# Absolute sums of the weights on ScalarE, the softmax tail at the end of each query tile, and two load buffers in the layer norm

### What does this kernel compute?

```python
def _weight_quant(w):
    scale = jnp.clip(jnp.mean(jnp.abs(w)), EPS, None)      # one number for each weight
    wq = jnp.clip(jnp.round(w / scale), -1.0, 1.0) * scale
...
def _bitlinear(x, w):
    return jnp.einsum('...i,oi->...o', _act_quant(x), _weight_quant(w))
...
x = x + _L0_attn_ref(_layernorm(x, axis=-1), Wq, bq, Wk, bk, Wv, bv, Wo, bo)   # 16 heads of 128
x = x + _L0_ffn_ref(_layernorm(x, axis=-1), w_gate, w_up, w_down)              # 2048 -> 8192 -> 2048
```

### What does the change do?

It has three parts. The layer norm's second pass loads into two buffers where it had four. The sums of |w| go to ScalarE (Abs with an accumulated sum, and a second small activation that adds to the accumulator), and the chunks are dealt out otherwise: six at the end of each head, four for each block of the output projection as before, and two for each block of the rounding, after which the closing sums now stand. In attention the pending matmuls are drained at the end of every query tile, and its tail is run there at once.

```diff
@@ -245,7 +245,7 @@
         t_fq = sb0("t_fq", [128, 1], F32)
         t_Ahi = sb0("t_Ahi", [128, 2048], F32)
         t_Alo = sb0("t_Alo", [128, 2048], F32)
-        xb = [sb0(f"p1_x{i}", [128, D], F32) for i in range(4)]
+        xb = [sb0(f"p1_x{i}", [128, D], F32) for i in range(2)]
         dump = sb0("p1_dump", [128, D], F32)
         NLN = OWN // 128 + S // 128
         lnsA = sb0("p1_lnsA", [128, NLN], F32)
@@ -282,7 +282,7 @@
 
         xin = [dm["x0"], dm["x1"]]
         sto = [dm["st0"], dm["st1"]]
-        rel = [(sS, 0)] * 4
+        rel = [(sS, 0), (sS, 0)]
         relo = [(sS, 0), (sS, 0)]
         ln_jobs = []
         if upto >= 1:
@@ -324,23 +324,19 @@
             vop("tensor_tensor", lnM[:], lnM[:], lnV[:], ALU.mult)
             vop("tensor_scalar", lnM[:], lnM[:], -1.0, None, ALU.mult)
             chain = (sV, sV.v)
-            wait(Y, (dm["x0"], dm["x0"].v), (dm["x1"], dm["x1"].v))
-            xinB = [dm["x0"], dm["kv0"], dm["x1"], dm["kv1"]]
             for i, (lsrc, ldst, tb) in enumerate(ln_jobs):
-                sl = i % 4
-                ring = Y
-                wait(ring, rel[sl])
-                dm_t = xinB[sl]
-                dm_t.inc(ring.dma_start(xb[sl][:], lsrc.ap()[tb * 128:(tb + 1) * 128, :]), 16)
-                so = i % 2
-                wait(Sc, (dm_t, dm_t.v), chain, relo[so])
-                sop("activation", lnb[so][:], xb[sl][:], AF.Identity,
+                sl = i % 2
+                wait(Y, rel[sl])
+                dm_t = xin[sl]
+                dm_t.inc(Y.dma_start(xb[sl][:], lsrc.ap()[tb * 128:(tb + 1) * 128, :]), 16)
+                wait(Sc, (dm_t, dm_t.v), chain, relo[sl])
+                sop("activation", lnb[sl][:], xb[sl][:], AF.Identity,
                     bias=lnM[:, i:i + 1], scale=lnV[:, i:i + 1])
                 rel[sl] = (sS, sS.v)
                 wait(Sc, (sS, sS.v))
-                dmo = sto[so]
-                dmo.inc(Sc.dma_start(ldst.ap()[tb * 128:(tb + 1) * 128, :], lnb[so][:]), 16)
-                relo[so] = (dmo, dmo.v)
+                dmo = sto[sl]
+                dmo.inc(Sc.dma_start(ldst.ap()[tb * 128:(tb + 1) * 128, :], lnb[sl][:]), 16)
+                relo[sl] = (dmo, dmo.v)
 
         tok_sin = [(sS, 0)]
         tok_ang = [(sV, 0)]
@@ -555,6 +551,7 @@
     p4as = ExitStack()
     sba = lambda name, shape, dt: p4as.enter_context(nc.sbuf_tensor(name, shape, dt))
     wa_tile = [sba(f"wa_t{i}", [128, 2048], F32) for i in range(2)]
+    wa_dump = sba("wa_dump", [128, 2048], F32)
     wa_acc = [sba(f"wa_acc{i}", [128, 1], F32) for i in range(3)]
     wa_tmp = sba("wa_tmp", [128, 1], F32)
     wa_tot = sba("wa_tot", [1, 1], F32)
@@ -569,16 +566,16 @@
         sem = [dm["wa0"], dm["wa1"]][slw]
         wait(G, wa_state["rel"][slw])
         sem.inc(G.dma_start(wa_tile[slw][:, :W], wd.ap()[r0:r0 + 128, c0:c0 + W]), 16)
-        toks = [(sem, sem.v), (sV, sV.v)]
+        toks = [(sem, sem.v)]
         if wa_state["first"]:
             toks.append((sG, sG.v))
             wa_state["first"] = False
-        wait(V, *toks)
-        vop("tensor_reduce", wa_tmp[:], wa_tile[slw][:, :W], AX.X, ALU.add,
-            apply_absolute_value=True)
-        wa_state["rel"][slw] = (sV, sV.v)
-        wait(V, (sV, sV.v))
-        vop("tensor_tensor", wa_acc[mi][:], wa_acc[mi][:], wa_tmp[:], ALU.add)
+        wait(Sc, *toks)
+        sop("activation", wa_dump[:, :W], wa_tile[slw][:, :W], AF.Abs,
+            accum_out=wa_tmp[:])
+        wa_state["rel"][slw] = (sS, sS.v)
+        sop("activation", wa_acc[mi][:], wa_tmp[:], AF.Identity,
+            bias=wa_acc[mi][:], scale=1.0)
 
     wa_items = []
     for mi, (wdt, Rr, Cc) in enumerate([(d_wgT, D, DF), (d_wuT, D, DF),
@@ -596,7 +593,7 @@
     def wa_epilogue():
         for mi, (Rr, Cc) in enumerate([(D, DF), (D, DF), (DF, D)]):
             b_swn, b_tau, b_invtau = wstats[mi]
-            wait(T, prel[5], (sS, sS.v), (sV, sV.v))
+            wait(T, prel[5], (sS, sS.v))
             top("matmul", pb[5][0:1, 0:1], wa_acc[mi][:], g_ones_col[:],
                 start=True, stop=True)
             wait(Sc, (sT, sT.v))
@@ -672,8 +669,6 @@
 
         load_head(0)
         Erel = [(sS, 0)] * NEB
-        pending2 = []
-        eitems = []
         ctxrel = [(dm["c0"], 0), (dm["c1"], 0)]
         csem = [dm["c0"], dm["c1"]]
         nbrel = [(sV, 0)]
@@ -750,7 +745,7 @@
             SCB = [0, 1, 4]
 
             def drain(pend, first_sum):
-                pkb, pt, etok = pend[0] if isinstance(pend[0], tuple) else pend
+                pkb, pt, etok = pend
                 eb = pkb % NEB
                 K_t = 8 * (pt + 1)
                 wait(T, etok, wv)
@@ -765,6 +760,7 @@
                     start=(pkb == 0), stop=(pkb == K_t - 1))
                 Erel[eb] = (sT, sT.v)
 
+            pending2 = []
             for t in range(4):
                 K_t = 8 * (t + 1)
                 for kb in range(K_t):
@@ -774,11 +770,9 @@
                         kTb[sl][:, kb * 128:(kb + 1) * 128],
                         qTb[sl][:, t * 512:(t + 1) * 512], start=True, stop=True)
                     qk_tok = sT.v
-                    if kb >= 3 and eitems:
-                        eitems.pop(0)()
                     while len(pending2) >= 3:
                         p_ = pending2.pop(0)
-                        drain(p_, p_[1])
+                        drain(p_, p_[0] == 0)
                     eb = kb % NEB
                     wait(Sc, (sT, qk_tok), Erel[eb], negB_tok)
                     sop("activation", Eb[eb][:], pb[bank][:], AF.Exp,
@@ -791,43 +785,30 @@
                         vop("tensor_tensor", Eb[eb][:], Eb[eb][:],
                             masks[:, (t * 8 + j) * 512:(t * 8 + j + 1) * 512], ALU.mult)
                         etok = (sV, sV.v)
-                    pending2.append(((kb, t, etok), kb == 0))
-                def mk_epi(h, t, cb):
-                    def e1():
-                        wait(V, (sT, sT.v), (sV, sV.v))
-                        vop("reciprocal", invr[:], p2S[0:1, :])
-                        p2rel[0] = (sV, sV.v)
-                    def e2():
-                        wait(T, p2Arel[0], (sV, sV.v))
-                        top("matmul", p2A[:], g_ones_row[:], invr[:],
-                            start=True, stop=True)
-                    def e3():
-                        wait(Sc, (sT, sT.v))
-                        sop("activation", bcb[:], p2A[:], AF.Identity)
-                        p2Arel[0] = (sS, sS.v)
-                    def e4():
-                        wait(V, (sS, sS.v), ctxrel[cb])
-                        vop("tensor_tensor", ctxb[cb][:], pb[2 + t % 2][:],
-                            bcb[:], ALU.mult)
-                        prel[2 + t % 2] = (sV, sV.v)
-                        wait(Sc, (sV, sV.v))
-                        csem[cb].inc(Sc.dma_start(
-                            d_ctxT.ap()[h * 128:(h + 1) * 128,
-                                        t * 512:(t + 1) * 512], ctxb[cb][:]), 16)
-                        ctxrel[cb] = (csem[cb], csem[cb].v)
-                    return [e1, e2, e3, e4]
-                if t == 3:
-                    while pending2:
-                        p_ = pending2.pop(0)
-                        drain(p_, p_[1])
-                eitems.extend(mk_epi(h, t, t % 2))
-                wa_feed(2)
+                    pending2.append((kb, t, etok))
+                while pending2:
+                    p_ = pending2.pop(0)
+                    drain(p_, p_[0] == 0)
+                avdone = (sT, sT.v)
+                wait(V, avdone, (sV, sV.v))
+                vop("reciprocal", invr[:], p2S[0:1, :])
+                p2rel[0] = (sV, sV.v)
+                wait(T, p2Arel[0], (sV, sV.v))
+                top("matmul", p2A[:], g_ones_row[:], invr[:], start=True, stop=True)
+                wait(Sc, (sT, sT.v))
+                sop("activation", bcb[:], p2A[:], AF.Identity)
+                p2Arel[0] = (sS, sS.v)
+                cb = t % 2
+                wait(V, (sS, sS.v), ctxrel[cb])
+                vop("tensor_tensor", ctxb[cb][:], pb[2 + t % 2][:], bcb[:], ALU.mult)
+                prel[2 + t % 2] = (sV, sV.v)
+                wait(Sc, (sV, sV.v))
+                csem[cb].inc(Sc.dma_start(
+                    d_ctxT.ap()[h * 128:(h + 1) * 128, t * 512:(t + 1) * 512],
+                    ctxb[cb][:]), 16)
+                ctxrel[cb] = (csem[cb], csem[cb].v)
             hrel[sl] = (sT, sT.v)
-        while pending2:
-            p_ = pending2.pop(0)
-            drain(p_, p_[1])
-        while eitems:
-            eitems.pop(0)()
+            wa_feed(6)
         barrier_all()
 
     if upto == 3:
@@ -906,8 +887,6 @@
             vop("tensor_reduce", sw_[3][:, tb:tb + 1], x1b[sl][:], AX.X, ALU.min)
             x1rel[sl] = [(x1sem[sl], x1sem[sl].v), (sS, sS.v), (sV, sV.v)]
             wa_feed(4)
-        wa_feed(len(wa_items))
-        wa_epilogue()
         wait(V, (sV, sV.v), (sS, sS.v))
```

(3 more changed lines are left out.)

### What does the profiler show before the change?

How to read it: one execution, slowest core, us unless ns; L and a number is a source line. 1 busy time by engine, 2 the same in 40 slices (tenths; PEclk the granted TensorE clock), 3 DMA queues, 4 the chain that set the end, 5 groups by cost and what they waited for, 6 DMA issues and landing times.

```text
span 10045.1 us, 91232 instructions; the slowest of 8 cores (10011.2 to 10045.1 us)
## 1 busy us (share of the span) xinstructions
PE 5965.1 (59%) x23698; PEld 2262.7 (23%) x23698; DVE 4623.2 (46%) x5216; ACT 1870.3 (19%) x3294; POOL 1353.6 (13%) x746
## 2 busy tenths in 40 slices
PE   0006476497666666666451188878878835563747
PEld 0002122143111111111120033333333312232323
DVE  6503233222444444444367376777777643325140
ACT  3530011000433433444110000000000011111010
POOL 0001122100000000000000233333333300000001
PEclk9999799798777777777775599999989967786868
DMA  2483321332222222222664444344344313343433
GB/s 88 145 286 76 68 50 50 66 74 74 73 83 75 75 83 84 83 74 82 167 217 169 131 130 125 121 131 126 124 125 129 107 56 112 131 147 103 162 108 132
DMA packets 637659, 1115.47 MB, mean 111 GB/s; under 512 B 339954, under 2 KB 421874, under 8 KB 567282
## 3 DMA queue, kind: packets, MB, share of 16 engines
q1 hardware_dynamic: 436836, 555.88, 18.7%
q10 hardware_dynamic: 158976, 302.06, 8.8%
q0 software_dynamic: 41360, 251.71, 8.0%
HBM read 874.62 MB, written 218.10 MB: 109 GB/s over the span
## 4 chain that ended last, share of the span: by engine, by line
DVE 37%; PE 28%; ACT 8%; issue 7%; DMA 7%; POOL 6%; SPq 3%; ACTq 2%; DVEq 1%; another core or an unknown queue 1%; POOLq 0%
PE pb L68 22%; DVE p_cu L68 5%; DVE wa_tmp L68 3%; PE p2S L68 3%; SPq L68 3%; DVE p_hqt L68 3%; POOL p_wdtb L68 3%; DVE t_w L68 3%; ACT p_E L68 2%; DVE p_pm L68 2%; DVE p_wf L68 2%; ACTq L68 2%; DVE p_invr L68 2%; DVE p_ht L68 2%; POOL k_pp_t L68 2%
## 5 line engine op out<-in xcount | busy, mean ns | idle before, releaser
L68 PE MATMUL pb<-p_wgt,p_xiT 128*128 128x512 bf16 x4096 | 1080.6, 424 | 761.8 <-DVE p_ht L68 421.5
L68 ACT ACTIVATE p_E<-pb,p_negB 128x512 bf16<-128x512 f32 x1280 | 879.7, 687 | 761.2 <-PE pb L68 586.6
L68 PE MATMUL pb<-p_wds,p_hTg 128*128 128x512 bf16 x4096 | 918.3, 388 | 92.0 <-DMA p_wds<-wdtd 83.7
L68 PE MATMUL p2S<-p_E,g_ones_colb 128*1 128x512 bf16 x1280 | 543.7, 425 | 422.4 <-DVE p_invr L68 421.2
L68 DVE TENSOR_TENSOR p_cu<-g_sxinv,p4a_swn 128x1 f32<-128x1 f32 x256 | 741.5, 2896 | 28.3 <-DVE p_cg L68 2.1
L68 PEld LDWEIGHTS pb<-p_wgt,p_xiT 128*128 128x128 bf16 x4096 | 427.9, 107 | 1396.2 <-issue 1037.1
L68 PE MATMUL pb<-k_pp_xT,k_pp_W 128*128 128x512 bf16 x2048 | 471.7, 385 | 293.8 <-ACT k_pp_qb L68 190.8
L68 PE MATMUL ptb<-g_ident,p_hqo 128*128 128x128 bf16 x1024 | 126.5, 298 | 782.9 <-DVE p_hqo L68 652.6
L68 PE MATMUL pb<-p_qT,p_kT 128*128 128x512 bf16 x1280 | 557.8, 441 | 42.2 <-ACT p_E L68 39.9
L68 ACT ACTIVATE p_sg<-pb,p_cg 128x512 f32<-128x512 f32 x256 | 175.9, 687 | 2183.2 <-DVE p_cu L68 1305.5
L68 DVE TENSOR_TENSOR p_E<-p_E,p_masks 128x512 bf16<-128x512 bf16 x512 | 217.9, 426 | 781.0 <-ACT p_E L68 775.9
(11 more groups left out here) (166 smaller groups left out, 6722.3 us busy)
## 6 DMA issues: line engine op xcount, KB each, us to landing
p_x<-xkv SPq DMA_DIRECT2D x64, 1024.0 KB, 6.0
wa_t<-wgT POOLq DMA_DIRECT2D x64, 1024.0 KB, 5.3
wa_t<-wuT POOLq DMA_DIRECT2D x64, 1024.0 KB, 5.6
wa_t<-wdT POOLq DMA_DIRECT2D x64, 1024.0 KB, 5.2
p_wf<-wdT SPq DMA_DIRECT2D x64, 1024.0 KB, 6.2
p_wf<-wgT SPq DMA_DIRECT2D x64, 1024.0 KB, 5.8
p_wf<-wuT SPq DMA_DIRECT2D x64, 1024.0 KB, 5.4
hfpd<-p_ht ACTq DMA_DIRECT2D x256, 256.0 KB, 3.1
```

What stands on the lines that cost most here:

```text
L68: real = getattr(eng, meth)(*a, **k)
```

### What were the times without the change?

| what | us |
|---|---|
| time before, median of 2 (lowest, highest) | 10100.44 (10047.02, 10153.87) |
| the profiled execution: its time; span of its slowest core | 10046.87; 10045.1 |
| PE busy | 5965.1 (59%) |
| VectorE (DVE) busy | 4623.2 (46%) |
| ScalarE (ACT) busy | 1870.3 (19%) |
| GpSimd (POOL) busy | 1353.6 (13%) |
| exp of the scores, ACT, 1280 times | 879.7 (687 ns each) |
| sums of \|w\|, DVE, 192 times | 438.9 (2286 ns each) |
| output projection matmuls, 1024 times | 256.2; PE idle before them 275.4 |
| row-sum matmuls of attention, 1280 times | 543.7; PE idle before them 422.4, mostly for the reciprocal |

### Did it help?

The kernel now needs 1.5% less time.

The changed kernel takes 9964.65 us (median, 9882.42 to 10008.93) where the kernel before, timed beside it, takes 10127.58 us. The ratio is 0.9847, 95% interval 0.9815 to 0.988: 1.5% faster. There the span falls from 10045.1 to 9880.9 us, 164.2 us less.

What follows compares the result with a forecast made beforehand. No engine bounds the whole kernel; each stage has its own limit. From an undisturbed 10047 us, minus 150, plus 50, plus 10, plus 10, attention 0, gave 9970 us; predicted 9980 us, range 9860 to 10120.

Steps and rivals of the forecast that it cites:

- the likeliest case, within 2%: Whole kernel: time within 2% of the kernel before, chance 0.80; faster by over 2% 0.14, slower by over 2% 0.06.
- Output projection, minus 150 us: Output projection: sums moved to ScalarE leave the chain TensorE waits on; 9 to 10 us saved in each of 16 blocks.
- Rounding, plus 50 us: Rounding: two chunks a block add 2 MB in 9 us, too much for DMA; a block becomes 11 to 12 us.
- Attention, 0 us plus or minus 80: Attention: tail run at once is even within a head, head's end slightly delayed; sum 0, plus or minus 80 us.
- within a head this is even, or 1 us worse: Attention, query tiles: tail at once, about 10 us in series, costs the same as the deferred tail or 1 us more.
- A head's end: Attention: tail hides behind the next head's loads, but six chunks on ScalarE, some 24 us, slightly delay the norm bound.
- strongest way to no gain: Each head's end: ScalarE waits for chunk loads 10 us longer than thought, 160 us over 16 heads, giving 10130 us.
- The last head's chunks, plus 10 us: End of attention: the last head's chunks on ScalarE add 10 us.
- Layer norm, plus 10 us: Layer norm: bound by DMA, share 0.91, with either number of buffers; two in place of four add 10 us.
- A stall's price: Attention, query tile: the deferred tail stalls TensorE 7.55 us, and the stall brings a slower matmul rate behind it.

### Why the prediction came out right, and which of its terms did not

**The main cause.** The kernel gains because the sums of |w| no longer stand in VectorE's queue in the output projection. There VectorE, in program order, came to read TensorE's results only behind four sums and the loads that they waited for, and TensorE waited for it. That stage went from 532.0 to 381.9 us, 150 us of the 164 us that the span lost. Moving only those 64 chunks of sums (128x2048 weights each) to ScalarE in the kernel before took the stage to 381.0 us, and the kernel to 0.9861 of its time (0.9801 to 0.9921), the full change to 0.9847. The rest of the change nearly cancels: attention gained 86 us and the time before it 8 us, and the other stages lost 80 us. A block of rows fell from 32 to 22.9 us, with TensorE's wait for VectorE down from 16.08 to 6.70 us; what ends it now is ScalarE, which waits for chunk loads, at a DMA share of 0.92.

**The time and the sum.** The prediction was 9980 us, the measured median 9964.65 us, inside the range of 9860 to 10120 us and the likeliest case, within 2%. But the sum started from an undisturbed execution, 10047 us, and came to 9970 us there: minus 77 us. The profiled execution lost 164 us, 10045.1 to 9880.9. That the forecast lies 15 us from the median is therefore in part luck: the median lies some 80 us above such an execution, before and after, and this covered the 87 us that the sum missed. The effect was about twice what the sum had, and the 10 us from 9970 to 9980 us had no reason given. The mechanism of the output projection and the rounding was forecast; the term that was mis-sized is attention.

- **Output projection, minus 150 us: right in size and cause.** Minus 150.1 us. A block was put at about 22 us, from the DMA share scaled to a shorter block and ScalarE's own work; it takes 22.9 us. ScalarE's sum of a chunk takes 1910 ns. The Trainium skill, page "ScalarE: Activation LUTs", section "What ACT_TABLE_LOAD costs", gives 186 ns plus 0.833 ns an element for an activation without pointer operands, an estimate of 1892 ns for 2048 elements; the trace agrees. The trace has two more instructions behind each sum, 0.19 us for reading the accumulator and 0.29 us for the add.
- **Rounding, plus 50 us: right in size, half right in cause.** It rose by 48.9 us, and by nothing in the two runs that put no chunks into it: 153.8 us with only the output projection's sums moved to ScalarE, 154.4 us with only the tail of the query tiles moved. The prediction had each block at 11 to 12 us for the transfers. The tile view of its result, kernel after (times run, shortest/median/longest ns, first and last start in us; then what VectorE waited for before it, us in all and times):

```profile
L68 DVE TENSOR_TENSOR p_xi<-p_qi,p_tq x16: 2291/2293/2293, 5196.2 to 5355.7; 128x2048 bf16<-128x2048 int32 x16
L68 ACTq DMA_DIRECT2D xintd<-p_xi x16: 338/338/367, 5198.6 to 5370.1; - x16
...
  DMA xintd<-p_xi: 18.6, 7
```

  Fifteen steps take 159.5 us, 10.6 us each, where they took 9.05 us (5417.6 to 5553.3 us before): about 24 us of the 49. Most of these 24 us are VectorE's waits for an earlier store of its result to land (18.6 us, none before); such a store is issued by ScalarE, behind a sum that waits for its own load. Only some 6 us more than before are waits for the loads of the rows (12.1 us where it was 5.7 us). How much of it full transfers cost, and how much ScalarE's queue, no run separates. The rest is the end: the last product starts at 5355.7 us, its store is issued by ScalarE only at 5370.1 us, behind chunks that wait for their loads, and the last chunks and the closing sums run on to 5387 us; before the change these stood in the output projection.
- **Attention, 0 us plus or minus 80: wrong, it gained 85.6 us.** The tail of a query tile is the reciprocal of its row sums, its spread over 128 partitions by a matmul, a copy, a product and a store; deferred, its steps are taken during the next tile, at once, right behind its last matmul. The step that failed is "within a head this is even, or 1 us worse". It priced the deferred tail at the stall and some slow matmuls behind it, and the tail at once at about 10 us, and called them even. The tail at once costs that: at 0.845 us a key block (the steady pace of the trace before), the 24.31 and 30.89 us from the reciprocal of a head's first and second tile to the next one (medians over the heads) hold 16 and 24 blocks, 13.5 and 20.3 us, and leave 10.6 to 10.8 us. The deferred tail cost 12.5 us, by the same reckoning (26.08 and 32.76 us). So 1.8 us is gained in each of these two steps of a head, and 2.1 us more over the head's end, 6 us a head. TensorE's waits in attention add up to the same: those for the reciprocal and for exp fell from 469 to 366 us, those for the norm bound of a head rose from 294 to 326 us, and its busy time fell by 15 us. Part of the old cost is TensorE's clock: after the 7.55 us of standing still it was granted half speed, 1.2 GHz, throughout the next 8 us, and matmuls of 512 columns took 0.58 to 0.63 us in place of 0.38 us. After the change, with 3.73 us of standing still and 2.03 us more behind it, the clock from 3514 to 3522 us has a mean of 0.59 and is full from 3522 us on. The windows, the first before the change, the other two after (busy us of PE, PEld, DVE, ACT, POOL; granted clock as a share of full speed, DMA share, GB/s):

```profile
3570.00:3578.00 8.00, 8.00 (x15) 1.33 (x14) 0.69 (x1) 2.07 (x4) 0.00 (x0) 0.50 0.07 28
...
3514.00:3522.00 8.00, 6.12 (x15) 1.11 (x16) 0.14 (x1) 4.93 (x8) 0.00 (x0) 0.59 0.06 18
3522.00:3530.00 8.00, 8.00 (x29) 1.87 (x27) 3.40 (x8) 6.06 (x9) 0.00 (x0) 1.00 0.00 0
```

  Over all of attention the mean granted clock rose only from 0.74 to 0.75, so little of the gain comes from it. The Trainium skill, page "TensorE: Matmul & The Clock Gate", Part 1, describes this gate: half rate after idleness, full rate after sustained work; the windows shown agree.
- **What made the old tail dear was its place behind two sums on VectorE, not that it was deferred.** Putting the sums on ScalarE, at the heads' ends, and leaving the tail deferred took attention, from its first reciprocal to its last, from 2263 to 2130 us; running the tail at once and leaving the sums on VectorE, behind it, took it to 2131 us. Either way the reciprocal no longer stands behind sums. The two gains, 133 us each, do not add: both take away the same wait, and together they give 81 us. With the sums off VectorE the deferred tail is the better one: the kernel that keeps it and has the rest of the change spans 9818.0 us, 63 us less than the full change.
- **A head's end: right in direction.** The prediction had the tail hide behind the next head's loads and the six chunks on ScalarE delay the norm bound (which the exps of a head subtract) slightly. They do: the full change is 2.8 us a head slower there than the tail at once with the sums on VectorE, some 42 us of the 51 us between these two in attention. Its strongest way to no gain, 10 us more at every head's end, did not come. One thing that neither kernel changes costs more there: in the program the loads and the bound of head h + 1 stand ahead of head h's own tiles, and TensorE's 294 us of waits for bounds before, 326 us after, lie in this stretch. No run moved them.
- **The last head's chunks, plus 10 us: 22.8 us.** They run on ScalarE after the last context store with nothing to hide behind, and the load of Wo, behind the barrier, is issued 26 us after that store where it was 2.8 us.
- **Layer norm, plus 10 us: nothing.** It moves 310 GB/s with two buffers and 318 with four, and the projections' first loads start at 729 to 731 us in the runs with two buffers and at 725 to 735 us in those with four.

**What is not settled.** The 8.0 us before attention are no more than the runs differ by (2515 to 2526 us on the cores read of all five kernels, with either number of buffers). The 7.4 us more from the first gate matmul on are within what the cores of one execution differ by (4301 to 4311 us before, 4298 to 4316 us after). Whether the deferred tail would gain as much with the sums still on VectorE, all six at a head's end, was not run.

### What carries over to other kernels?

Work that is not needed yet is free only on an engine, and at a place in its program, where nothing on the path stands behind it: the same 2.3 us sum on VectorE cost 150 us in one stage and 133 us in another by standing in front of short steps that TensorE waited for, and little where it stood behind them. Before a change is priced, mark the stages and price each one, since the 150 us gained in one were partly given back where the deferred work landed (49 and 23 us). And two fixes of the same wait must not be added up: each alone gave 133 us in the attention loop, both together 81. A mark that ends a stage can also move when work is dealt out otherwise: the last store of attention came 15 us later in one kernel only because six sums stood ahead of it.

### What did the runs show of the hardware that was not expected?

A stall's price was more than its length, as the prediction had it; that half the stall brings it too was not expected. After 7.55 us without matmuls TensorE was granted half its clock for the 8 us that followed, though it was busy throughout (8.00 us of 3570 to 3578 us); after the change, with stalls of 3.73 and 2.03 us, it had a mean of 0.59 over 8 us. So the slower matmuls belong to the price of a stall; the shorter stall did not remove them.

No engine was busy throughout in the stage that gained most: in the output projection after the change TensorE was busy 227 of 300 us, ScalarE 173 and VectorE 132, while the DMA share stood at 0.92 at 299 GB/s, close to the highest of the windows shown (318 GB/s in the layer norm before).
